# Loading the adjacency matrix in blocks by pairs, and accumulating four strips of the first product at once

## What was changed

A is loaded as blocks of 512 rows by 512 columns (1 MB), block (g,h) followed by (h,g), for the pairs (0,0), (0,1), ..., (3,3); x comes by four tiles among them. Each of 40 batches is one row tile by up to four column tiles; its mirror is one copy of up to 512 columns, all on ScalarE, instead of one copy for each 128. Forward transposes use two PSUM banks and mirrors two; the other four hold strips 0 to 3. Rows of S are complete by groups of four tiles, and degrees and G are made by groups. PE runs one list of steps: in step n the mirror of batch n-6, from n = 20 on three matmuls of the strips 0 to 3 (four steps for each tile of G), and the forward transposes of batch n. The centring of x moves from VectorE to GpSimd, tile by tile. `half_nodes` is made after the loop of VectorE's steps. Strips 4 and 5 follow, outside the loop over the rest.

```diff
+FIRST = QT
+LAG_M, LAG_X = 6, 20
...
+        ACC, FWD, MIR = bank[0:4], bank[4:6], bank[6:8]
...
+        PAIRS = [(g, h) for g in range(NQ) for h in range(g, NQ)]
+        BATCHES = QT * len(PAIRS)
+        def batch(n):
+            (g, h), i = PAIRS[n // QT], n % QT
+            return QT * g + i, QT * h + i if g == h else QT * h, QT * h + QT
...
 SyncE
-            for r in range(NT):
-                sp.dma_start(S[:, r, :], adj[r * P:(r + 1) * P, :]).then_inc(a_in[r], 16)
+            def block_in(q, g, h):
+                sp.dma_start(S[:, QT * g:QT * g + QT, h * D:(h + 1) * D],
+                             adj[g * D:(g + 1) * D, h * D:(h + 1) * D].rearrange("(t p) c -> p t c", p=P)).then_inc(a_in[q], 16)
+            for q, (g, h) in enumerate(PAIRS):
+                block_in(q, g, h)
+                if g != h:
+                    block_in(q, h, g)
+                if h == min(g + 1, NQ - 1):
+                    sp.dma_start(H0[:, QT * g:QT * g + QT, :], x_t[:, QT * g:QT * g + QT, :]).then_inc(x_in0[g], 16)
...
 TensorE
+            def forward(n):
+                t, c0_, c1_ = batch(n)
+                g, h = PAIRS[n // QT]
+                if n % QT == 0:
+                    pe.wait_ge(a_in[n // QT], 16 if g == h else 32)
+                if n >= 2:
+                    pe.wait_ge(s_added, n - 1)
+                for c in range(c0_, c1_):
...
+            def first_tile(t, k):
+                if k == 0:
+                    pe.wait_ge(lo_ready, t + 1)
+                    pe.wait_ge(g_ready, t + 1)
+                last = three(ACC[k][:, :], ring_hi[t % 2][:, k, :], ring_lo[t % 2][:, k, :],
+                             G_hi[:, t, :], G_lo[:, t, :], t == 0, t == NT - 1)
+                if k == FIRST - 1:
+                    last.then_inc(ring_used, 1)
+            for n in range(LAG_X + FIRST * NT):
+                if LAG_M <= n < BATCHES + LAG_M:
+                    mirror(n - LAG_M)
+                if n >= LAG_X:
+                    first_tile((n - LAG_X) // FIRST, (n - LAG_X) % FIRST)
+                if n < BATCHES:
+                    forward(n)
...
 ScalarE
+            def first_hi(t):
+                if t % QT == 0:
+                    act.wait_ge(s_added, rows_added(t // QT))
+                    act.wait_ge(mirrored, rows_mirrored(t // QT))
+                if t >= 2:
+                    act.wait_ge(ring_used, t - 1)
...
+            s_hi(FIRST, 0)
+            s_hi(FIRST, 1)
             act.wait_ge(dinv_in, 64)
             u_hi(0, 0)
+            u_hi(1, 1)
+            s_hi(FIRST, 2)
+            u_hi(2, 0)
+            s_hi(FIRST, 3)
+            u_hi(3, 1)
+            phase1(FIRST + 1, 1)
...
 VectorE (u_lo and s_lo follow the loop in the same order as u_hi and s_hi above)
+            STATS_AT = (8, 20, 30, 38)
+            for n in range(LAG_X + FIRST * NT):
+                if n < BATCHES:
+                    add(n)
...
+                t, k = (n - LAG_X + 6) // FIRST, (n - LAG_X + 6) % FIRST
+                if 0 <= t < NT and k == 1:
+                    first_lo(t)
+                if 0 <= t < NT and k == 3:
+                    scaled_lo(t)
+                for g in range(NQ):
+                    if STATS_AT[g] <= n < STATS_AT[g] + QT:
+                        stats0(QT * g + n - STATS_AT[g])
+            dve.wait_ge(dpow_ready, NQ)
+            nc.vector.tensor_scalar(deg_pos[:, :], deg[:, :], 0.0, None, ALU.is_gt).then_inc(deg_pos_ready, 1)
+            dve.wait_ge(deg_pos_ready, 1)
+            nc.vector.scalar_tensor_tensor(half_nodes[:, :], dpow[:, :], 0.5, deg_pos[:, :], ALU.mult, ALU.mult)\
+                .then_inc(hdinv_ready, 1)
...
 GpSimd
+            def centred(t):
+                pool.wait_ge(mv0_ready, t + 1)
+                nc.gpsimd.tensor_scalar(H0[:, t, :], H0[:, t, :], mv0[:, t, 0:1], 0.0,
+                                        ALU.subtract, ALU.max).then_inc(h0_ready, 1)
```

More of the change, by code:

```diff
@@ L51, in strip, with first_strips @@
         return tile.rearrange("p t (b x) -> p t b x", b=4)[:, :, :, bass.ds(32 * m, 32)]
+    def first_strips(t):
+        return S[:, t, :].rearrange("p (b x) -> p b x", b=4)[:, :, 0:32 * FIRST].rearrange("p b (m k) -> p m b k", k=32)
     def blocks(tile):
@@ L91, in build @@
     ring_lo = [at(f"ring_lo{b}", [P, QT, P], f32r, REG_R + 4 * KB + 2 * KB * b) for b in range(2)]
[L93 to L97, removed]
+    PARTS = NQ + 1
+    ident2 = at("ident2", [P, P], f32, REG_R + 8 * KB + 512)
+    bn0 = at("bn0", [P, NT, 6], f32, REG_R + 9 * KB)
+    mv0 = at("mv0", [P, NT, 2], f32, REG_R + 9 * KB + 512)
+    row_parts = at("row_parts", [P, NT, PARTS], f32, REG_R + 10 * KB)
     ident = at("ident", [P, P], f32, REG_R + 8 * KB)
@@ L167, in sem @@
             return ctx.enter_context(nc.semaphore(name))
-        a_in = [sem(f"a_in{r}") for r in range(NT)]
-        x_in0 = [sem(f"x_in0_{k}") for k in range(4)]
+        ACC, FWD, MIR = bank[0:4], bank[4:6], bank[6:8]
+        a_in = [sem(f"a_in{q}") for q in range(NQ * (NQ + 1) // 2)]
+        x_in0 = [sem(f"x_in0_{g}") for g in range(NQ)]
         bias_in = sem("bias_in")
@@ L183, in build @@
         ident_step, ident_ready, half_ready = sem("ident_step"), sem("ident_ready"), sem("half_ready")
-        t0_done, s_added, parts_act, mirror_done = (sem(k) for k in ("t0_done", "s_added", "parts_act", "mirror_done"))
-        parts_zero, parts_dve, ident2_ready = sem("parts_zero"), sem("parts_dve"), sem("ident2_ready")
+        t0_done, s_added, mirror_done, mirrored = (sem(k) for k in ("t0_done", "s_added", "mirror_done", "mirrored"))
+        ident2_ready, parts_zero = sem("ident2_ready"), sem("parts_zero")
         bn0_ready, mv0_ready, var0_ready, rstd0_ready = (
@@ L216, in build, with mirror_of, own, rows_added @@
         RING2, RING3 = NT * NQ, 2 * NT * NQ
[L218 to L230, removed]
-        def mirrors(n):
[L234 to L241, removed]
+        PAIRS = [(g, h) for g in range(NQ) for h in range(g, NQ)]
[3 more added lines that the diff above has]
+            return QT * g + i, QT * h + i if g == h else QT * h, QT * h + QT
+        def mirror_of(n):
+            (g, h), i = PAIRS[n // QT], n % QT
+            return QT * h + i, QT * g, QT * g + i if g == h else QT * g + QT
+        def mirrors(n):
+            return n - sum(1 for q, (g, h) in enumerate(PAIRS) if g == h and QT * q < n)
+        def own(g):
+            return PAIRS.index((g, g))
+        def rows_added(g):
+            return QT * (PAIRS.index((g, NQ - 1)) + 1)
+        def rows_mirrored(g):
+            return mirrors(QT * own(g) + QT)
+        MIRRORS = mirrors(BATCHES)
         def three(pe_out, hi_l, lo_l, hi_r, lo_r, first, last):
@@ L253, in _ @@
         def _(sp):
-            for r in range(NT):
-                sp.dma_start(S[:, r, :], adj[r * P:(r + 1) * P, :]).then_inc(a_in[r], 16)
-                if r < 4:
-                    sp.dma_start(H0[:, 4 * r:4 * r + 4, :], x_t[:, 4 * r:4 * r + 4, :]).then_inc(x_in0[r], 16)
+            def block_in(q, g, h):
[7 more added lines that the diff above has]
+                    sp.dma_start(H0[:, QT * g:QT * g + QT, :], x_t[:, QT * g:QT * g + QT, :]).then_inc(x_in0[g], 16)
             with nc.allow_non_contiguous_dma(reason="2048 values, one a partition and tile"):
@@ L268, in _ @@
                 sp.dma_start(bk_col[:, :], b_k.rearrange("(t p) -> p t", p=P)).then_inc(bias_in, 16)
+            sp.wait_ge(lo_ready, NT // 2 * NQ)
             sp.dma_start(bv_row[:, :], b_v.partition_broadcast(P)).then_inc(bias_in, 16)
-            sp.wait_ge(lo_ready, NT // 2 * NQ)
             for n, w_dram in enumerate((wq_t, wk_t, wv_t)):
@@ L340, in _ @@
             pe.wait_ge(ident_ready, 1)
+            def forward(n):
[6 more added lines that the diff above has]
+                for c in range(c0_, c1_):
+                    blk = FWD[n % 2][:, (c - c0_) * P:(c - c0_ + 1) * P]
+                    if c > t:
+                        last = nc.tensor.transpose(blk, S[:, c, t * P:(t + 1) * P], ident[:, :])
+                    else:
+                        if n == 0:
+                            pe.wait_ge(ident2_ready, 1)
+                        nc.tensor.matmul(blk, S[:, t, t * P:(t + 1) * P], ident[:, :], start=True, stop=False)
+                        last = nc.tensor.matmul(blk, ident2[:, :], ident[:, :], start=False, stop=True)
+                last.then_inc(t0_done, 1)
@@ L341, in mirror @@
             def mirror(n):
-                r, b, c0_, c1_ = STEPS0[n]
-                if below(r, c1_) == c0_:
+                c, t0_, t1_ = mirror_of(n)
+                if t0_ == t1_:
                     return
[L346 to L351, removed]
@@ L352, in mirror @@
-                last.then_inc(mirror_done, 1)
[L354 to L373, removed]
@@ L374, in _ @@
-            for n in range(len(STEPS0) - AHEAD, len(STEPS0)):
-                mirror(n)
-            pe.wait_ge(s_added, len(STEPS0))
+                g, h = PAIRS[n // QT]
```

(217 more changed lines are left out.)

## The computation

```python
h = relu(layernorm(x))                    # x: 2048 x 512
S = (A + A.T) * 0.5 + I                   # A = adj: 2048 x 2048
deg = S.sum(1); dinv = where(deg > 0, deg ** -0.5, 0)
x = x + (A @ (dinv[:, None] * S * dinv[None, :])) @ h
h = relu(layernorm(x))
q, k, v = h @ W_q.T + b_q, h @ W_k.T + b_k, h @ W_v.T + b_v
z = (q @ k.T) * 512 ** -0.5 * A
attn = softmax(where(z == 0, -10000, z), axis=1)
x = x + relu(attn @ v)
```

## Where the time went without the edit

| | before |
|---|---|
| median of 3 runs | 918.75 us |
| the profiled execution: its own time, and its span in the trace | 919.51 us, 917.7 us |
| TensorE (PE) matmul busy | 886.6 us, 97% |
| VectorE (DVE) busy | 479.5 us, 52% |
| ScalarE (ACT) busy | 247.2 us, 27% |
| share of PE in the chain that ended last | 93% (DMA 3%, SyncE's queue 2%) |

### Its profile

The page is one execution under the profiler, slowest core; times in us unless marked ns, Lnnn a source line. Parts: engine busy times, 40 slices in busy tenths (PEclk is TensorE's granted clock), DMA queues, the critical chain, the costliest instruction groups (busy, mean ns, idle before and its releaser), DMA issues.

```text
span 917.7 us, 11850 instructions
## 1 busy us (share of the span) xinstructions
PE 886.6 (97%) x4150; PEld 732.2 (80%) x4150; DVE 479.5 (52%) x985; ACT 247.2 (27%) x543; POOL 17.3 (2%) x28
## 2 busy tenths in 40 slices
PE   2879999999999999999999999999999999999997
PEld 2778888888877777777888888888888888888886
DVE  6685333335577777777653744244454444344442
ACT  0685322234232222222122122222112222221112
POOL 0110000000000000000000000000000000000000
PEclk9999999999999999999999999999999999999999
DMA  9931002100345555553100211121220112111200
GB/s 357 421 139 13 1 0 73 64 0 0 74 113 137 132 131 128 134 137 93 46 1 30 80 59 66 44 69 69 69 70 24 69 69 69 46 69 69 70 24 23
DMA packets 33826, 75.19 MB, mean 82 GB/s; under 512 B 8064, under 2 KB 11136, under 8 KB 29696
## 3 DMA queue, kind: packets, MB, share of 16 engines
q1 hardware_dynamic: 33792, 74.74, 25.9%
HBM read 66.33 MB, written 8.40 MB: 81 GB/s over the span
## 4 chain that ended last, share of the span: by engine, by line
PE 93%; DMA 3%; SPq 2%; DVE 1%; ACT 1%; issue 0%; DVEq 0%; ACTq 0%
PE bank L245 29%; PE bank L247 29%; PE bank L246 29%; PE bank L501 3%; DMA S<-in_adj 3%; SPq L255 2%; PE bank L432 1%; PE bank L350 1%; PE bank L361 1%; ACT S L597 0%; SPq L257 0%; DVE WvT L1023 0%; PE bank L369 0%; PE bank L370 0%; DVE G_lo L858 0%
## 5 line engine op out<-in xcount | busy, mean ns | idle before, releaser
L245 PE MATMUL bank<-G_hi,ring_hi 128*128 128x512 f32 x256 | 100.7, 393 | 4.8 <-DVE G_lo L858 4.8
L245 PE MATMUL bank<-U,ring_hi 128*128 128x512 f32 x256 | 103.9, 406 | 0.1
L245 PE MATMUL bank<-V,ring_hi 128*128 128x512 f32 x256 | 102.8, 402 | 0.0
L247 PE MATMUL bank<-U,ring_lo 128*128 128x512 f32 x256 | 102.5, 400 | 0.0
L246 PE MATMUL bank<-U,ring_hi 128*128 128x512 f32 x256 | 102.0, 398 | 0.0
L245 PE MATMUL bank<-HT,q_T 128*128 128x512 f32 x256 | 101.0, 395 | 0.0
L246 PE MATMUL bank<-G_lo,ring_hi 128*128 128x512 f32 x256 | 100.6, 393 | 0.0
L247 PE MATMUL bank<-G_hi,ring_lo 128*128 128x512 f32 x256 | 100.5, 393 | 0.0
L247 PE MATMUL bank<-V,ring_lo 128*128 128x512 f32 x256 | 100.1, 391 | 0.0
L247 PE MATMUL bank<-HT,q_T 128*128 128x512 f32 x256 | 99.9, 390 | 0.0
L246 PE MATMUL bank<-V,ring_hi 128*128 128x512 f32 x256 | 99.8, 390 | 0.0
(11 more groups left out here) (128 smaller groups left out, 1391.8 us busy)
## 6 DMA issues: line engine op xcount, KB each, us to landing
S<-in_adj SPq DMA_DIRECT2D x16, 1024.0 KB, 20.6
A_blk<-in_adj SPq DMA_DIRECT2D x64, 256.0 KB, 5.1
adj_row<-in_adj SPq DMA_DIRECT2D x15, 1024.0 KB, 4.8
H<-in_x SPq DMA_DIRECT2D x4, 1024.0 KB, 13.8
x_in<-in_x SPq DMA_DIRECT2D x16, 256.0 KB, 2.6
x_scratch<-x_out SPq DMA_DIRECT2D x16, 256.0 KB, 2.1
x_in<-x_scratch SPq DMA_DIRECT2D x16, 256.0 KB, 2.7
x<-x_out SPq DMA_DIRECT2D x16, 256.0 KB, 2.0
```

Of the source, the lines that this page charges most:

```text
L245: nc.tensor.matmul(pe_out, hi_l, hi_r, start=first, stop=False)
L247: return nc.tensor.matmul(pe_out, lo_l, hi_r, start=False, stop=last)
```

## Timing with the edit

New time over old: 1.0022, so close to no change.

The changed kernel takes 920.8 us (median of 20 runs, 919.25 to 922.62), the kernel before 918.52 us beside it (20 runs, 917.88 to 920.1). The ratio is 1.0022, 95% interval 1.0015 to 1.0029: slower by 2 us. The profiled execution spans 920.4 us, where it was 917.7.

The account below looks back on a forecast made before the run. TensorE was taken as the bound after the first 67 us, with waits for A, then the degrees and G before. Strips ending 15.5 us earlier, less 11.8 us given back, gain 3.7 us: 915 us, range 908.5 to 922.

Parts of the forecast that it names:

- the end of the four strips: End of strips 0 to 3 on TensorE: near 97 us instead of about 112.5, 15.5 us earlier.
- The loss: At strip 4, TensorE waits about 9.3 us for the scale vector, then 2.5 us of low clock: 11.8 us given back.
- The length of the trip: Scale vector's way through DRAM: 14.5 us, from 69.4 to about 84 us in the kernel before, hidden there.
- Start of the products: First product on TensorE near 32 us instead of 66.6, as row tiles 0 to 3 are complete after 8 of 20 MB.
- Steps 20 to 39: Interleaved steps: 60 products and some 130 transposes, about 29 us on TensorE and as much on VectorE; taken as 33 us.
- The two forward banks: In the interleaved steps, they tie TensorE and VectorE closely; stretching these by another 7 us gives 922 us; slower: chance 0.22.
- The rest, 44 steps and the last mirrors: After step 39, up to the strips' end: 44 steps of 0.67 us and the last mirrors add 31 us.
- Centring was suspected: GpSimd's centring ahead of the first degrees might stretch the interleaved steps by another 7 us: 922 us; slower: chance 0.22.

## Afterwards

### Why the time went up where a gain was predicted

**Main cause.** The change brings the end of the four strips that are accumulated at once (0 to 3) forward from 113.0 to 103.3 us, 9.7 us. It also moves the making of the vector that scales U behind the last split of G, so that its trip through DRAM (100.2 to 114.6 us) starts 3 us before those strips end. In the kernel before it ran from 69.4 to about 84 us, under the strips. Strip 4 covers 5.3 us of it; then TensorE waits 9.2 us and does its next 15 matmuls at 0.427 us instead of 0.227, 3.0 us more. 12.2 us lost against 9.7 won is 2.5 us; the spans differ by 2.7 and the medians by 2.3. With only the vector made early, at 78.7 us, the kernel took 910.3 us against 919.1 before: loss gone, gain whole.

**The loss was predicted well.** That the trip would now lie open was foreseen, with a wait of 9.3 us and 2.5 us of low clock behind it; 9.2 and 3.0 came. With 39 extra matmuls in the wait the slow ones behind it went away, and the kernel took 918.7 us, 2.5 less than the changed kernel beside the same runs (921.2). The Trainium skill, "TensorE: Matmul & The Clock Gate", gives 426.7 ns from start to start of 512-column matmuls at 1.2 GHz and 215.7 ns at 2.4 GHz ("Wait — 56ns, not 53.3ns?"). The trace agrees on the first (0.427 us) and shows 0.227 us for the second in this kernel. The length of the trip was read rightly too: 14.4 us, of which 10.9 us are one store of 8 KB in pieces of 4 bytes. The Trainium skill, "DMA: Bandwidth & Descriptors" (Rules for kernel authors), says that a non-contiguous last dimension costs one descriptor for each element; the trace agrees: 2064 packets are counted from 100.2 to 111 us, in which those 8 KB (2048 numbers) were stored.

**The step that failed is the gain: the end of the four strips.** They were to end near 97 us, 15.5 us earlier than before; they ended at 103.3 us, 9.7 us earlier. Against a loss of 12 us this turns 3.7 us faster into 2.3 us slower. The expected end was a sum of three terms, 32, 33 and 31 us, which make 96 and not 97, so that the terms together fall 7.3 us short of what was measured:

- Start of the products: 32 us expected, 35.3 measured. Centring on GpSimd isn't it: with no centring at all they started at 35.1 us. Row tiles 0 to 3 are not all that stands ahead: in TensorE's list the transposes of four more batches come before the first product, and with the mirrors among them they take it from 29.6 to 35.3 us, 1.2 us of that in waits for ScalarE's copies. No run changed this order, so how much of the 3.3 us it explains is not shown.
- Steps 20 to 39, in which transposes and products alternate: 33 us expected, 31.6 measured (35.3 to 66.9 us). The two forward banks, named as the way to a slower time, held nothing up: the one wait of TensorE that shows in these steps is 0.9 us at 42.4 us, for a block of A, and it was busy 10 of 10 us from 50 to 70 us.
- The rest, 44 steps and the last mirrors: 31 us expected, 36.4 measured, the largest miss. It was taken as TensorE's work alone, and a wait of 2.3 us with 1.7 us of low clock behind it was not in the sum. GpSimd takes 2.1 us for a centring that took VectorE 0.48, four of them (8.9 us) stand ahead of the last powers, VectorE waits for these and TensorE for its splits. With these four tiles alone back on VectorE (and the vector early) the strips ended 3.8 us earlier, and the kernel was at 906.6 us, 3.7 less than with only the vector early; with no centring at all the stretch took 32.2 us. Centring was suspected, but ahead of the first degrees, not of the last. Of the remaining 1.4 us, 0.7 are more work of TensorE than was counted (132 matmuls at 0.227 us each in place of 0.222); the rest is not accounted for.

The measured time lies near the 922 us that the prediction named for a slower outcome, but that is chance: what was named for it, steps 20 to 39 stretched by 7 us, did not happen.

**What was not the cause.** The loading by blocks of 2 KB rows went at 387 GB/s against 407 to 424 before (windows of 10 us), but after 20 us TensorE waited for it once, 0.9 us; before that there is one wait of 5 us for a block of A, at 14 to 19 us. VectorE's load showed as waits of TensorE once more was put on it: with all sixteen centrings there the kernel took 922.5 us, 1.4 more. The low clock behind the 5 us wait (0.74 from 20 to 30 us) does not show as the cause of the late start either. In the run with only the vector made early the transposes were at full speed again nearly 2 us sooner (0.84), but TensorE then waited 0.85 us instead of 0.24 for an add of VectorE, and the first product came at 35.4 us all the same.

### What to carry to other kernels

When a change shortens a stage, list what used to hide under its old length. A small transfer of 14 us costs nothing as long as its result has 14 us; here a value known at 78 us was made at 100 us because its lines stood behind a loop, and the whole gain went there. When work moves to a slower engine, look at every place where something stands behind it in that engine's order, the last group above all, where no other work is left to cover it. And if the forecast is the small difference of two large terms, an error of a third in one of them turns its sign: give the range for that.

### What the runs showed of the hardware

- One store of 8 KB in pieces of 4 bytes took 10.7 to 11.8 us from its issue to the next step in its queue, in all eight traces; that part of a wait differs by 1 us from one execution to the next.
- GpSimd took 2.1 us for subtract and max of 128 x 512 float32 by a scalar for each partition, VectorE 0.48 us: 4.4 times. The Trainium skill, "GPSIMD Engine Reference" (4.1 Engine selection), calls one-input operations there "roughly line-rate"; the measurement differs, and decides.
- After 2.3 us of idle time TensorE went on at 0.427 us a matmul for about 9 of them (1.7 us lost); after 9.2 us for 15 (3.0 us), in the kernel before after 4.8 us for 12 (2.5 us). After waits of 1.0 and 1.2 us, in two other runs, the next ones were at full speed. PE's busy share shows none of this: it was 10 of 10 us with 37 matmuls, or 46.
